# A recommendation network on one core: statistics of parts 0 to 14 aggregated during the last part's gather, and batches kept in natural order so that the sigmoid writes a flat row

## The chip, the core and the metric

The kernel runs on one core of a Trainium2 chip. Its engines are TensorE (PE, with its weight loads as PEld), VectorE (DVE), ScalarE (ACT), GpSimd (POOL) and SyncE (SP, which issues plain transfers). The metric is the time of one execution on the device in microseconds; before the change the median of three runs is 583.62 us (583.38 to 583.76).

## What is computed

The reference is a small recommendation network over a batch of 2048, with 13 dense inputs and 26 indices into 26 tables of 12500 rows of 64 floats:

```python
def _bn(x, g, b):
    m = x.mean(axis=0); v = x.var(axis=0)
    return g * (x - m) * jax.lax.rsqrt(v + EPS) + b
x = dense_inputs                                   # (2048, 13)
for W, b, g, be in bot:                            # 13 -> 512 -> 256 -> 64
    x = _bn(jax.nn.relu(x @ W + b), g, be)
embs = table rows picked by the indices            # (2048, 26, 64)
T = jnp.concatenate([embs, x[:, None, :]], axis=1) # (2048, 27, 64)
Z = jnp.einsum('bnd,bmd->bnm', T, T)
R = jnp.concatenate([x, upper triangle of Z], axis=1)   # 64 + 351
for W, b, g, be in top:                            # 415 -> 512 -> 256 -> 1
    h = _bn(jax.nn.relu(h @ W + b), g, be)
return jax.nn.sigmoid(h)
```

Every `_bn` needs the mean and the variance of a feature over the whole batch, so no layer behind it can start before the last batch member has passed the layer ahead of it.

## The kernel before

Five engine programs are written out by hand in `rec_program`, one function for each engine, and they are tied by semaphores. The order of the work on an engine is the order of its code.

**Loading and the bottom network** (first 80 us). SP loads indices, dense inputs and weights. Features lie on partitions and the batch along the free dimension, in 4 chunks of 512. The three bottom layers run on TensorE; ScalarE does bias and relu; VectorE takes statistics. `bn_stats` writes 6 numbers for a block of the batch, and `bn_aggr` (function `aggregate`, L743) makes one mean and one variance out of all blocks of a feature block.

**The gather loop** (parts 0 to 14 of 16). The batch is cut into 16 parts of 128. For each part GpSimd issues 26 indirect transfers (L320), each of which fetches 128 table rows into the tile `emb`; 3 slots of it alternate. TensorE transposes what landed (L441), VectorE copies it to `TT` (L853), TensorE multiplies each batch member's 27 vectors with each other (L455), VectorE and ScalarE copy the results to `Zs` (L254, L280), and TensorE applies the first top layer (L466, L469). ScalarE makes relu twice (L646, L648), VectorE takes `bn_stats` of each of the 4 feature blocks (L864) into `stats["top", 0]`, which has room for 16 tuples of 6 numbers for each block.

**The last part** (code from L474 for TensorE, L653 for ScalarE, L871 for VectorE). It is gathered in two halves of 64 members (L331), in groups of 8, 4 and 1 pairs of tables. The halves are handled with rearranged code: `last_transposes` (L479), `last_lower` (VectorE copies to `TT`, L267 and L269), `last_z` (L493), `last_take` (L254), `last_layer0` (L504, L507), `last_pre0` (VectorE copy, L886) and `last_back` (a transposition back, L516), `last_relu` (L892), and `last_stats` (L872). VectorE's order of the code matters here:

```python
last_lower(1, 0)
last_pre0(0)
...
last_stats(0); last_stats(2)
last_pre0(1)
aggregate("top", 0, (0, 2))
last_relu(1)
last_stats(1); last_stats(3)
layer1("top", (1, 3))      # begins with aggregate of blocks 1 and 3
```

`keep_clock(n, bank)` (L351) issues n matmuls on a tile of zeros; 15 of them stand between the last transposition back and the second top layer.

**The second top layer** (`layer1`): after the aggregation VectorE and ScalarE work out the scale of each feature (L756 to L737, with the square root on ScalarE, L588), fold it into the weights `w1_scaled` as a high part (L767 on VectorE, L599 on ScalarE) and a low part (L772), and TensorE runs 96 matmuls of 512 columns (L393, L399). TensorE waits ahead of the first of them for GpSimd's four subtractions too (`last_lo`, L340), and later for the low parts and for `shift_w` (L783).

**The output**: logits (L554), their mean and mean square (L690, L569, L694, L572), the scale, and a sigmoid (L699) into the tile `prob`, which SP writes out (L302). The host gives indices and dense inputs so arranged that a chunk holds the batch as (64 units, 8) with the two axes exchanged; the sigmoid's output pattern undoes that: it writes `prob` with a step of 8 floats.

Of the kernel before, what the change touches and what calls it, by code (L numbers as in the profile page):

```python
# [39 lines left out]
ACT = mybir.ActivationFunctionType  # L40

P = 128
B = 2048
# [4 lines left out]
DENSE = 13  # L48
H0, H1 = 512, 256
K0, K1 = H0 // P, H1 // P  # L50
EPS = 1e-5

QUAD = 32
NQ = P // QUAD
ZC = 7
UNIT = P // 2
PARTS = B // (2 * UNIT)
SLOTS = 3
LOOPS = (PARTS - 1) // SLOTS
LAST = PARTS - 1  # L60
# [3 lines left out]
TP = NF // 2  # L64
# [4 lines left out]
CHUNK = 512  # L69
CHUNKS = B // CHUNK  # L70
CU = CHUNK // UNIT
PW = NF
# [22 lines left out]
def rec_program(nc, idx, table, dense_t, params, identity, bw0, bw1, bw2, tw0x, twx, tw1, out):  # L95
    ctx = ExitStack()
    with ctx:
        def sb(name, shape, dt=F32):
            return ctx.enter_context(nc.sbuf_tensor(name, shape, dt))
# [4 lines left out]
        def sem(name):  # L104
            return ctx.enter_context(nc.semaphore(name))
# [20 lines left out]
        h0_part = sb("h0_part", [P, K0, 2 * UNIT])  # L126
# [11 lines left out]
        twx_sb = sb("twx_sb", [P, H0])  # L138

        stats = {("bot", 0): sb("stats_b0", [P, K0, CHUNKS, 6]), ("bot", 1): sb("stats_b1", [P, K1, CHUNKS, 6]),  # L140
                 ("bot", 2): sb("stats_b2", [P, 1, CHUNKS, 6]), ("top", 0): sb("stats_t0", [P, K0, PARTS, 6]),
                 ("top", 1): sb("stats_t1", [P, K1, CHUNKS, 6])}
        norm = {key: sb("norm_%s%d" % key, [P, 10, K0]) for key in
                [(n, l) for n in ("bot", "top") for l in range(3)]}
        moments = {key: sb("moments_%s%d" % key, [P, K0, 2]) for key in stats}
# [9 lines left out]
        logits = sb("logits", [P, CHUNK])  # L155
# [1 line left out]
        neg_mean = sb("neg_mean", [P, 1])  # L157
        logit_sq = sb("logit_sq", [P, CHUNK])
        sq_sum = sb("sq_sum", [P, 1])
        prob = sb("prob", [P, UNIT, CU])  # L160


        tr_bank = [ps("tr_bank%d" % k, [P, GROUP * P]) for k in range(2)]
# [32 lines left out]
        top0_stats = sem("top0_stats")  # L196
# [3 lines left out]
        w1_lo = {net: sem("w1_lo_" + net) for net in ("bot", "top")}  # L200
        shift_summed = {net: sem("shift_summed_" + net) for net in ("bot", "top")}

        last_transposed = sem("last_transposed")
        last_tt_v = sem("last_tt_v")
        last_tt_a = sem("last_tt_a")
# [30 lines left out]
        stored = sem("stored")  # L236

        def p_col(net, what, layer):
            at, width = PARAMS[net, what, layer]
            return par[:, at:at + width]  # L240
# [21 lines left out]
        def last_tt(copy, h, g, f):  # L262

            nb, n0 = len(last_blocks(g)), 2 * LAST_GROUPS[g][0]
            src = last_tr_bank[g][f * D:(f + 1) * D, 0:nb * P].rearrange("p (j e b) -> p j e b", j=nb, e=2)
            if g == len(LAST_GROUPS) - 1:
                return copy(TT[0:D, h, :, n0:n0 + 2].rearrange("p b e -> p e b"), src[:, 0, :, :])  # L267
            dst = TT[0:D, h, :, n0:n0 + 4 * nb].rearrange("p b (j n) -> p j n b", n=4)
            return copy(dst[:, :, 2 * f:2 * f + 2, :], src)  # L269
# [6 lines left out]
        def last_columns(h):  # L276
            return slice(LAST * 2 * UNIT + h * UNIT, LAST * 2 * UNIT + (h + 1) * UNIT)
# [7 lines left out]
        @block.sync  # L285
        def _(sp):

            sp.dma_start(idx_raw[:, FIRST_COLS], idx[:, FIRST_COLS]).then_inc(first_idx_loaded, 16)
            sp.dma_start(idx_raw[:, LATER_COLS], idx[:, LATER_COLS]).then_inc(idx_loaded, 16)
            sp.dma_start(dense_sb[:, :], dense_t).then_inc(bottom_loaded, 16)  # L290
            sp.dma_start(bw0_sb[:, :], bw0).then_inc(bottom_loaded, 16)
            sp.dma_start(par[:, :], params).then_inc(bottom_loaded, 16)
            sp.dma_start(w1_sb["bot"][:, :, :], bw1.rearrange("(k p) n -> p k n", p=P)).then_inc(bw1_loaded, 16)
            for dup in range(2):
                sp.dma_start(bw2_sb[:, :, dup * D:(dup + 1) * D],
                             bw2.rearrange("(k p) n -> p k n", p=P)).then_inc(bw1_loaded, 16)
            sp.dma_start(ident[:, :], identity).then_inc(ident_loaded, 16)
            sp.dma_start(tw0_sb[:, :, :], tw0x).then_inc(top_loaded, 16)
            sp.dma_start(twx_sb[:, :], twx).then_inc(top_loaded, 16)
            sp.dma_start(w1_sb["top"][:, :, :], tw1.rearrange("(k p) n -> p k n", p=P)).then_inc(top_loaded, 16)  # L300
            sp.wait_ge(prob_ready, 1)
            sp.dma_start(out, prob[0:P:QUAD, :, :].rearrange("p a b -> p (a b)")).then_inc(stored, 16)  # L302
            sp.wait_ge(stored, 16)


# [271 lines left out]
        def _(act):  # L577
# [28 lines left out]
            for n in range(CHUNKS * K0):  # L606
                ch, o = divmod(n, K0)
# [22 lines left out]
            with act.Fori(0, LOOPS) as it:  # L630
                for s in range(SLOTS):
                    i = it * SLOTS + s

                    for h in range(2):
                        half = slice(h * D, (h + 1) * D)
                        last = nc.scalar.activation(TT[half, 0, :, NF:V].rearrange("p b v -> p (b v)"),
                                                    x_all[half, bass.ds(i * (2 * UNIT) + h * UNIT, UNIT)],
                                                    ACT.Copy)
# [14 lines left out]
            for h in range(2):  # L653
                last = nc.scalar.activation(TT[0:D, h, :, NF:V].rearrange("p b v -> p (b v)"),
                                            x_all[0:D, last_columns(h)], ACT.Copy)
# [6 lines left out]
            for h in range(2):  # L662
# [10 lines left out]
                for f in range(2):  # L673
                    last = nc.scalar.activation(h0_part[:, 2 * f, h * UNIT:(h + 1) * UNIT],
                                                l0_bank[2][:, f * UNIT:(f + 1) * UNIT], ACT.Relu,
                                                bias=p_col("top", "b", 0)[:, 2 * f:2 * f + 1])
                last.then_inc(last_relu_a, 1)

            for o, relu in ((0, last_relu_a), (2, last_relu_a), (1, last_relu_v), (3, last_relu_v)):
# [16 lines left out]
            std("top", 2, out_bank[2][:, 0:1], sqmean_done, 1)  # L696

            act.wait_ge(coef_ready["top", 2], 1)
            nc.scalar.activation(prob[:, :, :].rearrange("p b u -> p u b"),  # L699
                                 logits[:, :].rearrange("p (u b) -> p u b", u=CU), ACT.Sigmoid,  # L700
                                 scale=norm["top", 2][:, 8, 0:1],
                                 bias=norm["top", 2][:, 9, 0:1]).then_inc(prob_ready, 1)

# [2 lines left out]
        def _(dve):  # L706
# [33 lines left out]

            def aggregate(net, layer, blocks):
                for k in blocks:
                    last = nc.vector.bn_aggr(moments[net, layer][:, k, :],  # L743
                                             stats[net, layer][:, k, :, :].rearrange("p a b -> p (a b)"))
                return last

            def coefficients(net, layer, scale_weights=None, blocks=None):


                v = norm[net, layer]  # L750
                w = layer_width(net, layer)
                step = chain(bn_step[net, layer], 0)

                step(aggregate(net, layer, range(w) if blocks is None else blocks))
                mean, var = moments[net, layer][:, 0:w, 0], moments[net, layer][:, 0:w, 1]
                step(nc.vector.tensor_scalar_add(v[:, 0, 0:w], var, EPS))  # L756
                scale_of(net, layer, step)
                if scale_weights:
                    scale_weights()
                step(nc.vector.tensor_tensor(v[:, 7, 0:w], v[:, 8, 0:w], mean, ALU.mult))  # L760
                nc.vector.tensor_tensor(v[:, 9, 0:w], p_col(net, "beta", layer), v[:, 7, 0:w],
                                        ALU.subtract).then_inc(coef_ready[net, layer], 1)
# [61 lines left out]
            for n in range(CHUNKS * K0):  # L824
                ch, o = divmod(n, K0)
# [10 lines left out]
            for k in range(K1):  # L836
                last = nc.vector.tensor_scalar_mul(w2_scaled[:, k, :], bw2_sb[:, k, :], norm["bot", 1][:, 8, k:k + 1])
# [31 lines left out]


            def last_stats(o):  # L871
                nc.vector.bn_stats(stats["top", 0][:, o, LAST, :], h0_part[:, o, :]).then_inc(top0_stats, 1)  # L872

            def last_lower(h, g):
                dve.wait_ge(last_transposed, h * len(LAST_GROUPS) + g + 1)
                last_tt(nc.vector.tensor_copy, h, g, 0).then_inc(last_tt_v, 1)

            def last_take(h):
                for y in range(2):
                    dve.wait_ge(last_z_done, h * 2 + y + 1)  # L880
                    take_z(nc.vector.tensor_copy, z_bank[y], h, (0, 1), y * RX // 2,
                           (y + 1) * RX // 2).then_inc(last_taken_v, 1)

            def last_pre0(h):
                dve.wait_ge(last_l0, h * 2 + 2)
                nc.vector.tensor_copy(pre0[:, h, P:HALF], l0_bank[1][:, 0:P]).then_inc(pre0_v, 1)  # L886
# [11 lines left out]
                last_lower(0, g)  # L898
            last_take(0)
            last_lower(1, 0)  # L900
            last_pre0(0)
            last_lower(1, 1)
            last_lower(1, 2)
# [2 lines left out]

            dve.wait_ge(last_relu_a, 2)
            last_stats(0)
            last_stats(2)
            last_pre0(1)  # L910
            dve.wait_ge(top0_stats, LAST * K0 + 2)
            aggregate("top", 0, (0, 2))
            last_relu(1)
            dve.wait_ge(last_relu_v, 2)
            last_stats(1)
            last_stats(3)

# [78 lines left out]
```

## Time and profile before

| | us |
|---|---|
| median of 3 runs (lowest, highest) | 583.62 (583.38, 583.76) |
| profiled execution, its own time | 583.09 |
| its span (first to last instruction) | 581.0 |
| GpSimd busy | 396.2 (68%) |
| TensorE busy / weight loads | 368.5 (63%) / 278.4 (48%) |
| VectorE busy | 238.6 (41%) |
| ScalarE busy | 190.0 (33%) |

The time lies 2.09 us above the span in this execution. A busy share is a mean over the whole program; what bounds a stage has to be read from that stage. The times in the rows are microseconds from the span's start unless marked ns.

### The profile page before, as it was taken

How to read it: one execution, taken by the hardware profiler on the slowest of the kernel's cores; microseconds unless marked ns; L12 is line 12 of the kernel's file. 1: busy time of each engine (PE TensorE's matmuls, PEld its weight loads, DVE VectorE, ACT ScalarE, POOL GpSimd, SP SyncE). 2: the span in 40 equal slices, each digit the busy share in tenths (PEclk: the TensorE clock that was granted, in tenths of full speed). 3: DMA queues.
4: the chain of work that ended last, by engine and by line, in shares of the span. 5: the costliest groups of instructions: out<-in, count | busy, mean ns of one | idle time of the engine just before them, and what ended most of it. 6: DMA issues, size and time to landing. Idle time of an engine off the chain costs nothing.

```text
span 581.0 us, 13877 instructions
## 1 busy us (share of the span) xinstructions
PE 368.5 (63%) x5806; PEld 278.4 (48%) x5827; DVE 238.6 (41%) x640; ACT 190.0 (33%) x509; POOL 396.2 (68%) x426
## 2 busy tenths in 40 slices
PE   6959768678678282735637281735637281767895
PEld 2328437466477161533526171533535170656682
DVE  5772354644634242424223242424234142453622
ACT  4742145425325050413214050413213050454223
POOL 5777777777777777777777777777777777771100
PEclk9999888687587666685859576575859575788998
DMA  8212122222222122222122221212222221220000
GB/s 245 53 26 28 25 29 28 28 29 28 30 28 28 27 28 29 29 27 29 25 29 30 27 29 26 29 27 28 30 29 27 28 27 26 30 27 9 2 0 1
DMA packets 15895, 18.30 MB, mean 31 GB/s; under 512 B 7614, under 2 KB 8894, under 8 KB 15695
## 3 DMA queue, kind: packets, MB, share of 16 engines
q0 software_dynamic: 13312, 13.66, 18.2%
q1 hardware_dynamic: 2524, 3.72, 1.9%
q8 instruction: 53, 0.87, 0.6%
q14 instruction: 6, 0.05, 0.0%
HBM read 17.34 MB, written 0.01 MB: 30 GB/s over the span
## 4 chain that ended last, share of the span: by engine, by line
POOL 66%; issue 22%; PE 7%; DVE 2%; ACT 2%; DMA 1%; POOLq 0%; DVEq 0%; ACTq 0%
POOL emb L320 63%; POOL emb L331 3%; PE l_bank L393 3%; PE l_bank L399 1%; PE l_bank L507 1%; ACT Zs L280 1%; DMA emb<-table,stage 0%; DVE moments_top L743 0%; PE l_bank L554 0%; DMA idx_raw<-idx 0%; PE l_bank L504 0%; PE tr_bank L479 0%; ACT prob L699 0%; DVE stats_t L872 0%; ACT norm_top L588 0%
## 5 line engine op out<-in xcount | busy, mean ns | idle before, releaser
L320 POOL DMA_INDIRECT emb<-table,stage x390 | 369.3, 947 | 121.6 <-issue 118.5
L280 ACT ACTIVATE Zs<-z_bank 27x112 f32<-27x112 f32 (+3 forms) x272 | 92.3, 339 | 209.6 <-PE z_bank L455 203.9
L441 PE MATMUL tr_bank<-ident,emb 128*128 128x128 f32 x195 | 39.7, 331 | 138.6 <-DMA emb<-table,stage 115.2
L254 DVE COPY Zs<-z_bank 27x112 f32<-27x112 f32 (+3 forms) x272 | 88.8, 326 | 47.9 <-PE z_bank L455 42.8
L469 PE MATMUL l_bank<-Zs,tw_sb 128*128 128x128 f32 x840 | 106.2, 279 | 0.0
L469 PEld LDWEIGHTS l_bank<-Zs,tw_sb 128*128 128x128 f32 x840 | 101.9, 197 | 0.0
L853 DVE COPY TT<-tr_bank 128x512 f32<-128x512 f32 (+1 forms) x60 | 55.7, 972 | 108.4 <-PE tr_bank L441 108.0
L441 PEld LDWEIGHTS tr_bank<-ident,emb 128*128 128x128 f32 x195 | 25.7, 162 | 151.0 <-issue 104.7
L455 PE MATMUL z_bank<-TT 64*27 64x26 f32 x3840 | 59.9, 220 | 30.6 <-issue 19.3
L455 PEld LDWEIGHTS z_bank<-TT 64*27 64x27 f32 x3840 | 54.4, 137 | 38.4 <-issue 36.1
L864 DVE BATCH_NORM_STATS2 stats_t<-h_part 128x128 f32 x60 | 17.7, 295 | 111.3 <-ACT hidden_hi L648 111.3
L646 ACT ACTIVATE h_part<-l_bank,par 128x128 f32<-128x128 f32 x60 | 22.0, 367 | 92.2 <-PE l_bank L469 92.2
L351 PE MATMUL tr_bank<-idle_operand 128*128 128x512 bf16 x95 | 41.6, 605 | 5.4 <-issue 5.4
L393 PE MATMUL l_bank<-hidden_hi,w_hi 128*128 128x512 f32 x64 | 26.5, 415 | 7.5 <-DVE w_hi L767 7.5
L409 PE MATMUL l_bank<-hidden,bw_sb 13*128 13x512 f32 x32 | 27.7, 1061 | 5.4 <-DMA par<-params 5.4
L466 PE MATMUL l_bank<-x_all,twx_sb 128*128 x120 | 27.2, 311 | 5.6 <-ACT Zs L280 5.4
L331 POOL DMA_INDIRECT emb<-table,stage x26 | 24.6, 944 | 7.9 <-issue 7.9
L466 PEld LDWEIGHTS l_bank<-x_all,twx_sb 128*128 128x128 f32 x120 | 20.0, 210 | 17.7 <-issue 17.7
L393 PE MATMUL l_bank<-hidden_lo,w_hi 128*128 128x512 f32 x64 | 26.0, 406 | 0.0
L351 PEld LDWEIGHTS tr_bank<-idle_operand 128*128 128x128 bf16 x112 | 13.7, 136 | 22.1 <-issue 20.7
L648 ACT ACTIVATE hidden_hi<-l_bank,par 128x128 f32 x60 | 21.5, 359 | 0.0
L409 PEld LDWEIGHTS l_bank<-hidden,bw_sb 13*128 13x128 f32 x32 | 10.5, 330 | 21.0 <-issue 15.1
(120 smaller groups left out, 276.0 us busy)
## 6 DMA issues: line engine op xcount, KB each, us to landing
emb<-table,stage POOLq DMA_INDIRECT x416, 2.7
tw_sb<-tw0x SPq DMA_DIRECT2D x1, 1792.0 KB, 8.7
bw_sb<-bw SPq DMA_DIRECT2D x1, 512.0 KB
tw_sb<-tw SPq DMA_DIRECT2D x1, 512.0 KB, 11.5
twx_sb<-twx SPq DMA_DIRECT2D x1, 256.0 KB, 9.7
idx_raw<-idx SPq DMA_DIRECT2D x1, 169.0 KB, 2.8
bw_sb<-bw SPq DMA_DIRECT2D x2, 64.0 KB
hidden<-dense_t SPq DMA_DIRECT2D x1, 104.0 KB
```

The costliest lines, as they stand in the source:

```text
L254: last = copy(dst, src[:, :, ZC * q:ZC * q + w])
L280: return nc.scalar.activation(dst, src, ACT.Copy)
L320: pool.indirect_dma_start(out=emb[:, s, k, h, :], out_offset=None, in_=table, in_offset=bass.IndirectOffsetOnAxis(ap=stage[:, s, col:col + ...
L331: pool.indirect_dma_start(out=emb_last[:, h, k, :], out_offset=None, in_=table, in_offset=bass.IndirectOffsetOnAxis(ap=stage[:, LAST_SLOT, ...
L351: nc.tensor.matmul(bank[:, :], idle_operand[:, 0:P], idle_operand[:, :], start=True, stop=True)
L393: nc.tensor.matmul(bank, w1_scaled["hi"][:, k, o * P:(o + 1) * P], hidden0[part][:, k, ch * CHUNK:(ch + 1) * CHUNK], start=(n == 0 and par ...
L409: nc.tensor.matmul(bank, bw0_sb[:, o * P:(o + 1) * P], dense_sb[:, ch * CHUNK:(ch + 1) * CHUNK], start=True, stop=True).then_inc(mm_done[" ...
L441: tr = nc.tensor.transpose(tr_bank[g % 2][:, c * P:(c + 1) * P], emb[:, s, k, :, :].rearrange("p h d -> p (h d)"), ident[:, :])
L455: mm = nc.tensor.matmul(bank[QUAD * j:QUAD * j + V, x * ZM:(x + 1) * ZM], one, one[:, 1:V], start=True, stop=True)
L466: nc.tensor.matmul(acc, twx_sb[:, cols], x_all[:, bass.ds(i * (2 * UNIT), 2 * UNIT)], start=True, stop=False)
L469: mm = nc.tensor.matmul(acc, tw0_sb[:, c, cols], Zs[:, c, :], start=False, stop=(c == ZC - 1))
L853: nc.vector.tensor_copy(TT[:, 0, :, n0:n0 + w].rearrange("p b n -> p n b"), tr_bank[g % 2][:, 0:w * UNIT].rearrange("p (n b) -> p n b", n= ...
```

## The change

Two things are changed. First, the statistics of the first top layer over parts 0 to 14 are aggregated on their own, in a new piece of VectorE code that stands between `last_lower(1, 0)` and `last_pre0(0)`: a memset of the count 1920, four `bn_aggr` over 15 tuples each, and a multiplication of the variances by 1920. The result is a tuple (count, mean, count times variance) for each feature block in the new tile `merged`, beside which `bn_stats` of the last part writes its 6 numbers. The two later `aggregate` calls of this layer read these 9 numbers instead of 96. Second, the host arranges indices and dense inputs in natural order, so that the sigmoid reads and writes flat rows.

```diff
-  ("bot", 2): sb("stats_b2", [P, 1, CHUNKS, 6]), ("top", 0): sb("stats_t0", [P, K0, PARTS, 6]),
+  ("bot", 2): sb("stats_b2", [P, 1, CHUNKS, 6]), ("top", 0): sb("stats_t0", [P, K0, LAST, 6]),
+  merged = sb("merged", [P, K0, 9])
-  prob = sb("prob", [P, UNIT, CU])
+  prob = sb("prob", [P, CHUNK])
...
-  sp.dma_start(out, prob[0:P:QUAD, :, :].rearrange("p a b -> p (a b)")).then_inc(stored, 16)
+  sp.dma_start(out, prob[0:P:QUAD, :]).then_inc(stored, 16)
...
-  nc.scalar.activation(prob[:, :, :].rearrange("p b u -> p u b"),
-                       logits[:, :].rearrange("p (u b) -> p u b", u=CU), ACT.Sigmoid,
+  nc.scalar.activation(prob[:, :], logits[:, :], ACT.Sigmoid,
...
   for k in blocks:
-      last = nc.vector.bn_aggr(moments[net, layer][:, k, :],
-                               stats[net, layer][:, k, :, :].rearrange("p a b -> p (a b)"))
+      tuples = (merged[:, k, :] if (net, layer) == ("top", 0)
+                else stats[net, layer][:, k, :, :].rearrange("p a b -> p (a b)"))
+      last = nc.vector.bn_aggr(moments[net, layer][:, k, :], tuples)
...
-  nc.vector.bn_stats(stats["top", 0][:, o, LAST, :], h0_part[:, o, :]).then_inc(top0_stats, 1)
+  nc.vector.bn_stats(merged[:, o, 3:9], h0_part[:, o, :]).then_inc(top0_stats, 1)
...
   last_lower(1, 0)
+  dve.wait_ge(top0_stats, LAST * K0)
+  nc.vector.memset(merged[:, :, 0:1], float(LAST * 2 * UNIT))
+  for o in range(K0):
+      last = nc.vector.bn_aggr(merged[:, o, 1:3],
+                               stats["top", 0][:, o, :, :].rearrange("p a b -> p (a b)"))
+  last.then_inc(earlier_stats, 1)
+  dve.wait_ge(earlier_stats, 1)
+  nc.vector.tensor_scalar_mul(merged[:, :, 2:3], merged[:, :, 2:3],
+                              float(LAST * 2 * UNIT)).then_inc(earlier_stats, 1)
   last_pre0(0)
...
   last_pre0(1)
+  dve.wait_ge(earlier_stats, 2)
   dve.wait_ge(top0_stats, LAST * K0 + 2)
   aggregate("top", 0, (0, 2))
...
-  dense_t = get("r_dense_inputs").reshape(CHUNKS, UNIT, CU, DENSE).transpose(3, 0, 2, 1).reshape(DENSE, B)
-  idx = get("r_sparse_inputs").reshape(CHUNKS, UNIT, CU // 2, 2, TP, 2)
-  idx = idx.transpose(5, 1, 0, 2, 4, 3).reshape(P, PARTS * PW)
+  dense_t = get("r_dense_inputs").T
+  idx = get("r_sparse_inputs").reshape(PARTS, 2, UNIT, TP, 2)
+  idx = idx.transpose(4, 2, 0, 3, 1).reshape(P, PARTS * PW)
```

Where the new piece stands in VectorE's order: between the copy of the first group of the second half's transposes (`TT<-tr_bank 64x4x2x64`) and the copy of the first half's layer output (`pre<-l_bank`). Before:

```order
L269 COPY TT<-tr_bank 64x4x2x64
L886 COPY pre<-l_bank 128x128
L269 COPY TT<-tr_bank 64x2x2x64
L267 COPY TT<-z_bank 64x2x64
L892 TENSOR_SCALAR h_part<-l_bank,par 128x64 x2
```

Now:

```order
L271 COPY TT<-tr_bank 64x4x2x64
L904 MEMSET merged 128x4
L906 BN_AGGR merged<-stats_t 128x2 x4
L910 TENSOR_SCALAR merged<-merged 128x4
L888 COPY pre<-l_bank 128x128
L271 COPY TT<-tr_bank 64x2x2x64
```

Six instructions are added ahead of the copy `pre<-l_bank`; nothing else of this piece has moved.

The second place, also on VectorE, is the end of the last part, from the last statistics to the first step of the scale. Before:

```order
L872 BN_STATS stats_t<-h_part 128x6 x2
L886 COPY pre<-l_bank 128x128
L743 BN_AGGR moments_top<-stats_t 128x2 x2
L892 TENSOR_SCALAR h_part<-l_bank,par 128x64 x2
L872 BN_STATS stats_t<-h_part 128x6 x2
L743 BN_AGGR moments_top<-stats_t 128x2 x2
L756 TENSOR_SCALAR norm_top<-moments_top 128x4
```

Now:

```order
L874 BN_STATS merged<-h_part 128x6 x2
L888 COPY pre<-l_bank 128x128
L746 BN_AGGR moments_top<-merged 128x2 x2
L894 TENSOR_SCALAR h_part<-l_bank,par 128x64 x2
L874 BN_STATS merged<-h_part 128x6 x2
L746 BN_AGGR moments_top<-merged 128x2 x2
L758 TENSOR_SCALAR norm_top<-moments_top 128x4
```

The order is the same; the two pairs of `BN_AGGR` read `merged` (9 numbers) in place of `stats_t` (96 numbers).

## Rows read from the trace of the kernel before

**Rows 1.** The page: the chain that ended last, shares of the span.

```profile
POOL 66%; issue 22%; PE 7%; DVE 2%; ACT 2%; DMA 1%; POOLq 0%; DVEq 0%; ACTq 0%
```

**Rows 2.** Chain in order of time, from 538 us (start, us, what).

```profile
538.50 0.49 DVE stats_t L872 x2
...
539.30 0.94 DVE moments_top L743 x2
```

**Rows 3.** Timeline of VectorE, 520 to 543 us (start, us, engine, line, operation [idle before]).

```profile
521.40 1.16 DVE L269 COPY TT<-tr_bank 64x512 f32<-64x512 f32 x1 [1.47 <-PE tr_bank L479]
528.30 0.29 DVE L886 COPY pre<-l_bank 128x128 f32<-128x128 f32 x1 [5.74 <-PE l_bank L507]
...
540.16 0.41 DVE L892 TENSOR_SCALAR h_part<-l_bank,par 128x64 f32<-128x64 f32 x2
...
541.12 1.03 DVE L743 BATCH_NORM_AGGREGATE moments_top<-stats_t 128x2 f32<-128x96 f32 x2
542.19 0.17 DVE L756 TENSOR_SCALAR norm_top<-moments_top 128x4 f32<-128x4 f32 x1
```

**Rows 4.** Timeline of TensorE, 520 to 544.1 us.

```profile
520.25 1.11 PE L479 MATMUL tr_bank<-ident,emb 128*128 128x128 f32 x4 [3.91 <-DMA emb<-table,stage]
...
528.19 0.44 PE L479 MATMUL tr_bank<-ident,emb 128*128 128x128 f32 x2
...
539.36 0.33 PE L516 MATMUL l_bank<-ident,pre 128*128 128x128 f32 x1 [0.42 <-DVE pre L886]
539.74 3.19 PE L351 MATMUL z_bank<-idle_operand 128*128 128x512 bf16 x14
544.02 0.47 PE L393 MATMUL l_bank<-hidden_hi,w_hi 128*128 128x512 f32 x1 [1.10 <-DVE w_hi L767]
```

**Rows 5.** Timeline of VectorE: a pair of aggregations over 24 numbers.

```profile
568.22 0.39 DVE L743 BATCH_NORM_AGGREGATE moments_top<-stats_t 128x2 f32<-128x24 f32 x2
```

**Rows 6.** Timeline of GpSimd and ScalarE between 540 and 543 us.

```profile
540.99 0.87 POOL L340 TENSOR_TENSOR hidden_lo<-h_part,hidden_hi 128x128 fp32r<-128x128 f32 x2 [1.23 <-ACT hidden_hi L681]
542.25 0.30 ACT L588 ACTIVATE norm_top<-moments_top,eps_col 128x4 f32<-128x4 f32 x1 [1.14 <-DVE moments_top L743]
```

**Rows 7.** Timeline of ScalarE at the end.

```profile
577.50 1.30 ACT L699 ACTIVATE prob<-logits,norm_top 128x512 f32<-128x512 f32 x1
```

**Rows 8.** Groups of ScalarE by form (count, busy us, mean ns, idle before).

```profile
L625 ACT ACTIVATE x_all<-x_all,norm_bot 128x2048 f32<-128x2048 f32 x1 | 2.1, 2095 | 1.3 <-DVE norm_bot L761 1.3
L280 ACT ACTIVATE TT<-tr_bank 64x512 f32<-64x512 f32 x2 | 2.3, 1174 | 1.3 <-PE tr_bank L479 1.3
L280 ACT ACTIVATE TT<-tr_bank 64x256 f32<-64x256 f32 x2 | 1.4, 695 | 0.9 <-PE tr_bank L479 0.9
L588 ACT ACTIVATE norm_top<-moments_top,eps_col 128x4 f32<-128x4 f32 x1 | 0.3, 297 | 1.1 <-DVE moments_top L743 1.1
L694 ACT ACTIVATE logit_sq<-logits,neg_mean 128x512 f32<-128x512 f32 x1 | 0.7, 721 | 0.7 <-DVE neg_mean L938 0.7
L690 ACT ACTIVATE logits<-l_bank,bias_top 128x512 f32<-128x512 f32 x1 | 0.7, 687 | 4.2 <-PE l_bank L554 4.2
```

**Rows 9.** Timeline of GpSimd: the last gather, and the longest one of the loop.

```profile
523.74 0.95 POOL L331 DMA_INDIRECT emb<-table,stage  x1 [0.30 <-issue]
40.74 1.25 POOL L320 DMA_INDIRECT emb<-table,stage  x1 [0.30 <-issue]
```

**Rows 10.** Time to landing of the gather issued at 523.74.

```profile
DMA to landing us min/median/max: 2.7/2.7/2.7
```

**Rows 11.** Timeline of 35.6 to 37.2 us, VectorE beside a gather.

```profile
35.75 0.94 POOL L320 DMA_INDIRECT emb<-table,stage  x1 [0.30 <-issue]
36.35 0.34 DVE L756 TENSOR_SCALAR norm_bot<-moments_bot 128x4 f32<-128x4 f32 x1
```

**Rows 12.** Stretches: us, PE, PEld, DVE, ACT, POOL busy (x), granted clock, DMA, GB/s.

```profile
520.00:526.00 6.00, 5.53 (x41) 4.85 (x44) 1.16 (x1) 1.40 (x3) 3.77 (x4) 0.50 0.21 30
544.00:566.00 22.00, 21.98 (x98) 18.14 (x99) 8.69 (x19) 5.13 (x9) 0.00 (x0) 1.00 0.00 1
```

More of the change, by code:

```diff
@@ L201, in rec_program @@
         shift_summed = {net: sem("shift_summed_" + net) for net in ("bot", "top")}
+        earlier_stats = sem("earlier_stats")
         last_transposed = sem("last_transposed")
```

## The prediction

> **What bounds the kernel now.** I read the chain that ended last first, because it says which engine's work would have to shrink. Two thirds of it is GpSimd, and most of the rest is GpSimd's own gap between two gathers [rows 1]: up to about 517 us the kernel is a row of 416 gathers, and nothing that VectorE or ScalarE does there is on the path. The change touches none of those gathers. What counts is the tail behind the last landing that the path waits for: TensorE stands idle for 3.91 us until it comes, just ahead of 520.25, and reaches the last gathered rows at 528.19 [rows 4]. So I next read the chain in order of time at the end of the last part. The reader is to see in it that VectorE leads there: statistics at 538.50, a copy, a pair of aggregations [rows 2], then relu, statistics and a second pair of aggregations, back to back [rows 3]. Only behind these come the scale, the scaled weights and, at 544.02, the first matmul of the second top layer, which waited 1.10 us for VectorE's weights [rows 4]. From there TensorE runs without a gap to 566 us [rows 12]. The last stage is a straight line as well: the sigmoid at 577.50 [rows 7], and nothing behind it but the store, for which SP waits on the sigmoid. So both things that the change shortens lie on the path, each as a short piece of a long program. A measurement of this kernel can tell some 0.2%, that is 1.17 us, from no change; the bound for "faster" is 583.62 - 1.17 = 582.45.
>
> **First term: the aggregation.** A pair of `bn_aggr` over 96 numbers each takes 1.03 us [rows 3]; a pair over 24 numbers takes 0.39 [rows 5]. That is (1.03 - 0.39)/72 = 8.9 ns for each further number of a pair. Over 9 numbers a pair takes 0.39 - 15 x 0.0089 = 0.26 us by this line. Bounds: not more than the 24-number pair, 0.39, and not less than nothing; 0.26 is taken since the line is extended only by 15 numbers from a measured point.
>
> The two pairs are worth different amounts. The first one stands ahead of `last_relu`, which also waits for TensorE's second transposition back. That one runs 539.36 + 0.33 = 539.69 [rows 4]. With the aggregation ending at about 539.30 + 0.26 = 539.56, VectorE has to wait for it, and the relu starts at some 539.73 in place of 540.16 [rows 3]: 0.43 us, although the pair itself got 0.7 us cheaper. This is what is late next at that place. The second pair is bare: its result goes to the square root (542.25) [rows 6] and to L756 (542.19) [rows 3], so it gives the whole 1.03 - 0.26 = 0.77. Together 1.20 us, if all that follows moves with it.
>
> Does it? TensorE has to be free. Behind the transposition it works off 15 matmuls on zeros, of which 14 are recorded over 3.19 us from 539.74 [rows 4]; with the last one's length of 0.38 they stand (3.19 - 0.38)/13 = 0.216 apart, the last starts at 542.55, and the next matmul finds its place at 542.77. The scaled weights would now let it start at 544.02 - 1.20 = 542.82. So the filler hides nothing yet, but it is only 0.05 us from being the next bound. Were the modelled end, 542.93, the limit, the term would be 1.09. GpSimd's four subtractions also stand ahead of the first matmul; their last pair ends at 540.99 + 0.87 = 541.86 [rows 6] and starts from the same relu, so it moves forward by 0.43 to 541.43: not a bound. The low weights, the shift and the relu of the layer keep their distances, since they are released by the same VectorE chain or by TensorE itself. **Term: -1.20, bounds -1.09 and, with 0.39 for a pair, -(0.43 + 0.64) = -1.07.**
>
> **The added piece.** At its place VectorE ends a copy at 521.40 + 1.16 = 522.56 and then sits idle for 5.74 us until 528.30, waiting for TensorE [rows 3]. What is put there is four aggregations over 90 numbers, a memset and a small multiplication. By the line above the four cost 2 x (0.39 + 66 x 0.0089) = 1.95 us, the two others 0.17 each as the nearest small operation (L756) [rows 3]; 2.3 us in all, done at about 524.9. The statistics that it waits for are VectorE's own, of part 14, and stand ahead of it in VectorE's order, so the wait is over when it comes. Queued behind it are the copy `pre` and all of the last part; TensorE is the only one that waits for that copy, and it comes 3.4 us later than the piece ends. Cost: 0. The cover is TensorE's layer on the first half; were it gone, the 2.3 us would be bare. The added wait for `earlier_stats` ahead of the first pair was met 14 us earlier: 0.
>
> One resource is new beside this piece: GpSimd is still issuing gathers, the last one at 523.74, which lands at 523.74 + 2.7 = 526.44 [rows 9, 10]. TensorE comes for it at 528.19 [rows 4], so there is 1.75 us of slack. What a gather loses beside VectorE is bounded by the slowest of the loop, 1.25 us against 0.95 [rows 9]: 0.3 us for each of the two or three under way in these 2.3 us, inside the slack. Cost 0, and 0 at both ends. The Trainium skill, SBUF — State Buffer, section "SBUF: two separate sides", speaks against this change: it describes the port pair that VectorE and GpSimd share as an exclusive lock, under which descriptors for a gather cannot be written while certain VectorE operations run. This case has a row that looks like that lock from the other side: L756 over 4 numbers took 0.34 us beside a gather that ended at 36.69, exactly when it did [rows 11], and 0.17 without one [rows 3]. By the skill's rule, read at its worst, the sum would lose 0.55 us; rival 3 works this out from rows.
>
> The same lock could meet L756 in the tail: it would now come at about 540.99, while GpSimd subtracts until 541.43. But the reciprocal behind it also waits for the square root, which ends at 542.55 - 1.20 = 541.35 [rows 6], 0.1 ahead of GpSimd. I put 0 here, with 0.1 as the upper bound.
>
> **Second term: the sigmoid.** It takes 1.302 us over 512 columns, written with a step of 8 floats [rows 7]. Flat ones of this size take 0.687 and 0.721 [rows 8]. The strided copies to `TT` show where the difference comes from: 1174 ns for 512 and 695 for 256 columns, that is 1.87 ns a column, where flat ones go from 297 ns (4 columns) to 721 (512), 0.835 a column [rows 8]. The sigmoid takes both scale and bias from a tile; so does L625, 2095 ns over 2048 columns, which leaves 2095 - 2048 x 0.835 = 385 ns as its fixed part. Then the flat sigmoid takes 385 + 512 x 0.835 = 813 ns, and the one of now comes out at (1302 - 385)/512 = 1.79 ns a column, close to the other strided ones. **Term: 0.813 - 1.302 = -0.49.** Bounds: -0.62 (if it were as the 687 ns row), and 0 (if the sigmoid as a function, and not the step, is what costs). I take -0.49 as the row nearest in kind has two operands too. Nothing runs beside it, and the store moves with it. The Trainium skill, ScalarE: Activation LUTs, in its section "Step-by-step: what each stage is for", says that each element costs the same whatever the function; no row here shows another sigmoid, so this speaks only to the bound of 0.
>
> **The host's order and the tiles.** Gathers, loads and the store keep number and shape; only which table rows come together changes: 0, with the scatter of landing times as noise. Tiles behind `stats_t0` move by a few bytes: 0.
>
> **Sum.** -1.20 - 0.49 = -1.69. The profiled execution's span goes from 581.0 to 579.3 and its own time from 583.09 to 581.40; the median of the runs lies 0.53 above that execution, and I carry it over: 583.62 - 1.69 = 581.93, say 581.9. Its own bounds are 581.8 (-1.20 - 0.62) and 582.1 (-1.07 - 0.49).
>
> **Rivals.**
> 1. *The aggregations do not bring the start of the layer forward.* Either the time of `bn_aggr` is not in its numbers, or TensorE's start is held by something that I have not seen. Against it: 24 and 96 numbers differ by a factor of 2.6 in time, and TensorE's wait names VectorE. It leaves 583.62 - 0.49 = 583.13. Chance 0.08.
> 2. *The sigmoid is slow as a function.* For it: no flat sigmoid is in the trace. Against it: its price for a column is that of the strided copies. 583.62 - 1.20 = 582.42, on the edge of what can be told. Chance 0.06.
> 3. *The new piece holds up the gathers.* If GpSimd could write nothing for all of its 2.3 us, the last gather would land at 528.74, 0.55 after TensorE wants it: 582.48. Against it: at most 0.3 was ever lost beside VectorE. Chance 0.04. The lock of the port pair that the Trainium skill describes in SBUF — State Buffer, read as lasting for the whole piece, would be such a hold-up.
> 4. *Slower: the clock.* From 520 to 526 us TensorE was granted 0.50, its 1.2 GHz level, behind the 3.91 us in which it had nothing to do [rows 4]; from 544 to 566 it had 1.00, 2.4 GHz [rows 12]. If the shifted tail fell into such a stretch of 6 us inside the second top layer, 3 us of its work would be lost: 583.62 - 1.69 + 3.0 = 584.93. It decides from 2.86 us lost (1.69 + 1.17), a half-clock stretch of 5.7 us. Against it: the idle time ahead of the layer gets shorter, 1.1 us to nearly none, and the filler stays. Chance 0.05.
> 5. *Both terms shrink or are eaten by scatter of the landings*, for reasons that the trace does not show, to 582.5 or more. Chance 0.05.
>
> **How the numbers follow.** The forecast has 0.72. Faster by over 0.2% are the forecast and half of rival 2: 0.75. Within 0.2% are rival 1, the other half of 2, 3 and 5: 0.20. Slower is rival 4: 0.05. The range reaches from 581.5 (the lower bound less 0.3 of scatter, the runs shown spreading over 0.38) to 583.2, which takes in rivals 1 to 3.
>
> **What would show it.** Right: `BATCH_NORM_AGGREGATE` over 9 numbers at 0.26 to 0.30 us a pair; VectorE idle for about 0.1 us ahead of the second relu; the first L393 matmul some 1.2 us earlier, with its wait for VectorE down to about zero; the new piece between 522.6 and 525 with idle time of over 3 us behind it; the sigmoid at 0.81 us. Wrong: an idle time or a late landing ahead of the second half's transposes; a clock below 1.00 behind 544; a sigmoid still at 1.3; TensorE's filler ending after the weights are ready.

## The result and the profile after

| | us |
|---|---|
| before, 6 runs of this comparison | 583.52 (582.23 to 583.76) |
| changed, 6 runs | 581.22 (580.6 to 581.63) |
| ratio | 0.9964, 95% interval 0.9953 to 0.9974 |
| profiled execution of the changed kernel: own time, span | 581.63, 579.8 |

The gain of the medians is 2.30 us where 1.69 was forecast; the time lies 0.28 us below the range. The interval of the ratio leaves room for anything from 1.5 to 2.7 us. The profiled executions show less: the changed one's own time is 1.46 us shorter (583.09 to 581.63), its span 1.2 us; the other 0.26 lies outside the span. 2.30 and 1.2 cannot both be the worth of the change, and the study is about what lies between them.

First the two terms. VectorE's timeline of the changed kernel, the added piece and the end of the last part (start, us, line, operation, [idle before]), answering to [rows 3]:

```profile
521.12 1.17 DVE L271 COPY TT<-tr_bank 64x512 f32<-64x512 f32 x1 [1.51 <-PE tr_bank L481]
522.13 0.54 DVE L906 BATCH_NORM_AGGREGATE merged<-stats_t 128x2 f32<-128x90 f32 x1
522.24 0.06 DVE L904 MEMSET merged<- 128x4 f32 x1
522.60 1.33 DVE L906 BATCH_NORM_AGGREGATE merged<-stats_t 128x2 f32<-128x90 f32 x3
523.97 0.41 DVE L910 TENSOR_SCALAR merged<-merged 128x4 f32<-128x4 f32 x1
527.06 0.29 DVE L888 COPY pre<-l_bank 128x128 f32<-128x128 f32 x1 [2.69 <-PE l_bank L509]
...
539.65 0.25 DVE L746 BATCH_NORM_AGGREGATE moments_top<-merged 128x2 f32<-128x9 f32 x2
540.16 0.47 DVE L894 TENSOR_SCALAR h_part<-l_bank,par 128x64 f32<-128x64 f32 x2 [0.25 <-PE l_bank L518]
540.66 0.48 DVE L874 BATCH_NORM_STATS2 merged<-h_part 128x6 f32<-128x128 f32 x2
541.18 0.26 DVE L746 BATCH_NORM_AGGREGATE moments_top<-merged 128x2 f32<-128x9 f32 x2
541.48 0.46 DVE L758 TENSOR_SCALAR norm_top<-moments_top 128x4 f32<-128x4 f32 x1
541.98 0.18 DVE L733 RECIPROCAL norm_top<-norm_top 128x4 f32<-128x4 f32 x1
```

The added piece is done at 524.38 and followed by 2.69 us of idle time. A pair of aggregations takes 0.25 and 0.26 us, and in front of the relu VectorE now waits 0.25 us for TensorE. TensorE's timeline at the same place, for [rows 4], and GpSimd's, for [rows 6]:

```profile
519.97 1.11 PE L481 MATMUL tr_bank<-ident,emb 128*128 128x128 f32 x4 [3.94 <-DMA emb<-table,stage]
...
539.79 0.33 PE L518 MATMUL l_bank<-ident,pre 128*128 128x128 f32 x1 [0.43 <-DVE pre L888]
539.95 3.40 PE L353 MATMUL z_bank<-idle_operand 128*128 128x512 bf16 x15
543.36 0.47 PE L395 MATMUL l_bank<-hidden_hi,w_hi 128*128 128x512 f32 x1
...
541.05 0.87 POOL L342 TENSOR_TENSOR hidden_lo<-h_part,hidden_hi 128x128 fp32r<-128x128 f32 x2 [0.86 <-ACT hidden_hi L683]
```

From the start of the last transposition back (L516 before, L518 now) to the first matmul of the second top layer it was 544.02 - 539.36 = 4.66 us; it is 543.36 - 539.79 = 3.57. The term is 1.09. The wait of 1.10 us for VectorE's weights is gone from the row. The sigmoid, for [rows 7]:

```profile
576.82 0.81 ACT L701 ACTIVATE prob<-logits,norm_top 128x512 f32<-128x512 f32 x1
```

It went from 1.30 to 0.81, and everything between the first of those matmuls and the sigmoid takes what it took: 577.50 - 544.02 = 33.48 before, 576.82 - 543.36 = 33.46 now. So the profile holds 1.09 + 0.49 + 0.02 = 1.60 us of gain, and takes 0.4 back: the last transposition back stands at 539.79 instead of 539.36, although the awaited gather landed 0.28 us earlier (519.97 against 520.25). Stretches of both kernels show what happened (columns as in [rows 12]; the granted clock is the third from the end). Changed:

```profile
518.00:524.00 6.00, 4.03 (x26) 3.13 (x28) 4.38 (x14) 2.89 (x8) 4.47 (x6) 0.50 0.18 26
534.00:538.00 4.00, 4.00 (x45) 3.83 (x40) 0.00 (x0) 0.28 (x1) 0.00 (x0) 0.57 0.00 0
```

Before:

```profile
518.00:524.00 6.00, 3.53 (x23) 2.85 (x26) 3.00 (x9) 3.19 (x9) 4.48 (x6) 0.62 0.20 26
534.00:538.00 4.00, 3.19 (x51) 2.93 (x53) 0.47 (x3) 0.97 (x5) 0.00 (x0) 1.00 0.00 0
```

In this execution TensorE was granted half its clock a second time, around 534 to 538 us, while it computed the last half's first top layer; in the profiled execution of the kernel before it was not. The start of that layer and its first 28 matmuls on `Zs`, before and then changed:

```profile
534.81 0.44 PE L504 MATMUL l_bank<-twx_sb,x_all 128*64 128x128 f32 x4 [2.71 <-ACT Zs L280]
535.05 1.73 PE L507 MATMUL l_bank<-tw_sb,Zs 128*64 128x128 f32 x28
...
533.57 0.44 PE L506 MATMUL l_bank<-twx_sb,x_all 128*64 128x128 f32 x4 [2.72 <-ACT Zs L282]
533.81 2.84 PE L509 MATMUL l_bank<-tw_sb,Zs 128*64 128x128 f32 x28
```

From the start of this layer (534.81 before, 533.57 changed) to the start of the last transposition back it took 4.55 us before and 6.22 now, 1.67 more. From the second half's first transposes to the start of this layer it took 14.56 us before and 13.60 now, 0.96 less: the earlier stretch at half clock ended sooner. With the landing 0.28 earlier that is 1.67 - 0.96 - 0.28 = 0.43, the whole of what the profile takes back.

### The profile page after: what moved, and what is told of

The parts are those of the page before. It is cut to its first block, busy times and chain, and to the rows that moved or that the text cites. A ratio compares the mean times of both kernels' runs of the same rounds, so it can differ in the third digit from the quotient of the medians.

```text
span 579.8 us, 13905 instructions
## 1 busy us (share of the span) xinstructions
PE 373.9 (64%) x5827; PEld 276.7 (48%) x5827; DVE 239.1 (41%) x646; ACT 189.4 (33%) x509; POOL 395.8 (68%) x426
## 4 chain that ended last, share of the span: by engine, by line
POOL 66%; issue 22%; PE 7%; ACT 1%; DVE 1%; DMA 1%; POOLq 0%; DVEq 0%; ACTq 0%
POOL emb L322 63%; POOL emb L333 3%; PE l_bank L395 3%; PE l_bank L509 1%; PE l_bank L401 1%; ACT Zs L282 1%; PE z_bank L353 1%; DMA emb<-table,stage 0%; PE l_bank L556 0%; DMA idx_raw<-idx 0%; PE l_bank L506 0%; PE tr_bank L481 0%; PE l_bank L518 0%; PE tr_bank L353 0%; ACT logit_sq L696 0%
## 5 line engine op out<-in xcount | busy, mean ns | idle before, releaser
L353 PE MATMUL tr_bank<-idle_operand 128*128 128x512 bf16 x112 | 48.5, 604 | 0.0
```

The source lines that it names most:

```text
L353: nc.tensor.matmul(bank[:, :], idle_operand[:, 0:P], idle_operand[:, :], start=True, stop=True)
```

## The experiments

Three theories. **1:** the two terms, 1.6 us, are all, and 2.30 is scatter of the runs. **2:** the change moves the half-clock stretches to a cheaper place. **3:** the natural order of the batch shortens gathers or landings.

**The changed kernel once more.** No edit.

> The changed kernel once more, beside its parts. Theory 1 (the two terms and nothing else): from the last transposition back to the first matmul of the second top layer 3.57 us as in the first profile (4.66 before), sigmoid 0.81, together 1.58 us, and the runs lie 1.6 us below the kernel before within 0.3. Theory 2 (the change also moves TensorE's half-clock stretch in the tail to a cheaper place): the gain stays above 2.0 us and the profiles show the half-clock stretch between 519 and 540 us at other places than before. Theory 3 (the natural order of the batch shortens the gathers or their landings): as theory 2 in time, but the gain shows in the time at which the last awaited gather lands.

581.78 us (580.83 to 582.39, 11 runs) against 583.33 (582.17 to 584.25, 33 runs): ratio 0.9975, interval 0.9966 to 0.9984, a gain of 1.55 us (0.9 to 2.0 by the interval). The profile has 543.26 - 539.69 = 3.57 and a sigmoid of 0.81 again. Theory 1 fits within 0.1; theories 2 and 3 asked for more than 2.0.

**The aggregation alone.** Host order, `prob` and sigmoid as before, the rest as in the change.

> Only the aggregation is changed; batch order and strided sigmoid as before. Theory 1: 1.1 us faster than before. Theory 2: 1.5 to 1.9 us faster, with the half-clock stretch moved as in the changed kernel. Theory 3: 1.1 us faster.

582.43 us (581.36 to 583.03), ratio 0.9986 (0.9977 to 0.9995): 0.90 us faster where theory 1 said 1.1 (the interval reaches from 0.3 to 1.3), with 543.31 - 539.74 = 3.57. Its half-clock stretches lie as in the changed kernel's profile, and yet it doesn't gain 1.5.

**The flat sigmoid alone.** `merged` and the added piece taken out again, host order and sigmoid as in the change.

> Only the batch order and the flat sigmoid are changed; aggregation as before. Theory 1: 0.49 us faster, sigmoid 0.81 us. Theory 2: 0.5 us faster. Theory 3: 0.9 to 1.2 us faster.

582.91 us (581.77 to 583.97), ratio 0.9994 (0.9985 to 1.0003): 0.42 us, which is not distinct from none by itself but is what the row says (0.81 us). Without the aggregation its profile too shows the second half-clock stretch (0.57 in 534 to 538), so the second stretch does not need the added piece.

**The batch order alone.**

```diff
-  dense_t = get("r_dense_inputs").reshape(CHUNKS, UNIT, CU, DENSE).transpose(3, 0, 2, 1).reshape(DENSE, B)
+  dense_t = get("r_dense_inputs").T
```

(and `idx` alike.)

> Indices and dense inputs in natural order as in the change, but the sigmoid still writes with a step of 8 floats, so that the output comes out in another order. Theories 1 and 2: the time of before within 0.2 us, sigmoid 1.30 us. Theory 3: 0.4 to 0.7 us faster.

583.21 us (582.33 to 583.87), ratio 1.0002 (0.9993 to 1.0011), sigmoid 1.30. The order costs and gives nothing that can be told. The interval's lower end, 0.4 us faster, still touches theory 3; the gathers settle it. The last one starts between 523.24 and 524.00 us in the eleven profiles with the natural order and between 523.40 and 523.74 in the three with the old one, and the median time to landing is 2.7 or 2.8 us in all of them: theory 3 falls.

Up to the sigmoid this program and the one before it, the flat sigmoid alone, are the same. Yet TensorE's clock in 534 to 538 us was 1.00 in this profile and 0.57 in that one. So the second stretch comes and goes with the same work.

**Is the cover real?** The added piece stands in front of the first pair of aggregations instead:

```diff
-  dve.wait_ge(top0_stats, LAST * K0)
-  nc.vector.memset(merged[:, :, 0:1], float(LAST * 2 * UNIT))
...
   last_pre0(0)
...
   last_pre0(1)
+  dve.wait_ge(top0_stats, LAST * K0)
+  nc.vector.memset(merged[:, :, 0:1], float(LAST * 2 * UNIT))
...
   dve.wait_ge(earlier_stats, 2)
```

> The added piece (memset, four aggregations over 90 numbers, multiplication) is moved from behind the copy of the second half's first group to just ahead of the first pair of aggregations, where nothing covers it. From the pieces' durations in the changed kernel's profile (1.8 us from the first aggregation's start to the end of the last, and the multiplication) the first matmul of the second top layer should come 1.8 to 2.1 us later, 5.4 to 5.7 us behind the last transposition back, and the whole gain of the aggregation be lost: about 583.6 us. If the piece had a cost at its place in the changed kernel already, less than 1.8 us would be lost.

583.42 us (582.59 to 584.08, 10 runs), ratio 0.9997 (0.9988 to 1.0006): the whole gain is gone, that of the sigmoid too. TensorE's row:

```profile
545.48 0.47 PE L395 MATMUL l_bank<-hidden_hi,w_hi 128*128 128x512 f32 x1 [1.69 <-DVE w_hi L769]
```

545.48 - 540.22 = 5.26 us behind the last transposition back, 1.69 more than 3.57 and 0.60 more than the 4.66 of the kernel before, which is about what the sigmoid gives. I had expected 1.8 to 2.1; the 0.25 us in which VectorE had waited for that transposition absorb part. The two together, 1.94, lie in the range that stood for a piece without cost at its place in the change.

**Is the filler the next bound?** The changed kernel with fewer matmuls on zeros ahead of the second top layer:

```diff
-  keep_clock(15, z_bank[0])
+  keep_clock(8, z_bank[0])
   layer1("top")
```

> The changed kernel with 8 in place of 15 matmuls on zeros ahead of the second top layer. If the filler is now the bound by itself, the first matmul comes up to 0.2 us earlier. If VectorE's chain ends at the same moment (weights' first half at 543.20, matmul 543.36 in the profile), it stays at 3.5 us behind the last transposition back, as with 15: no change in time within 0.2 us, unless the clock falls behind the longer idle time, which would cost 1 us or more.

581.80 us (581.25 to 582.5, 10 runs), ratio 0.9972 (0.9963 to 0.9982): the time of the changed kernel. The row says who holds the start:

```profile
543.59 0.47 PE L395 MATMUL l_bank<-hidden_hi,w_hi 128*128 128x512 f32 x1 [1.51 <-DVE w_hi L769]
```

543.59 - 540.02 = 3.57 as with 15. The clock does not fall behind the idle 1.51 us (1.00 in 544 to 566), and shortening the filler alone gives nothing. With 15 the filler ends at 539.95 + 3.40 = 543.35 and the matmul starts at 543.36, so filler and VectorE end together; that shortening VectorE's chain alone would give nothing either follows from this row and was not run.

**What made VectorE's chain 0.1 us longer than forecast?** GpSimd's four subtractions are left out of the kernel with 8 fillers.

```diff
-  pool.wait_ge(last_hi, n + 1)
...
-  pool.tensor_tensor(hidden0["lo"][:, o, part], h0_part[:, o, :], hidden0["hi"][:, o, part],
-                     ALU.subtract).then_inc(last_lo, 1)
...
-  pe.wait_ge(last_lo, K0)
+  pe.wait_ge(last_hi, K0)
```

> The kernel with 8 fillers, and GpSimd's four subtractions of the last part left out (the low parts of the last 128 batch members keep the bottom network's values, so that part of the second top layer is computed with other numbers; TensorE waits for the high parts instead). Theory S (VectorE's multiplication behind the second pair of aggregations takes 0.46 us in place of 0.17, and the second relu pair 0.48 in place of 0.42, because GpSimd is subtracting at that time): they fall back to 0.17 and 0.42, and the first matmul of the second top layer comes 3.45 us behind the last transposition back in place of 3.57. Rival N (the 0.46 belongs to the new place of the tile or to the instruction ahead of it): 0.46 stays.

```profile
540.21 0.48 DVE L888 TENSOR_SCALAR h_part<-l_bank,par 128x64 f32<-128x64 f32 x2 [0.25 <-PE l_bank L512]
541.54 0.17 DVE L752 TENSOR_SCALAR norm_top<-moments_top 128x4 f32<-128x4 f32 x1
542.00 0.18 DVE L727 RECIPROCAL norm_top<-norm_top 128x4 f32<-128x4 f32 x1 [0.29 <-ACT norm_top L584]
```

Half right. The step at L756 (L758 after the change) falls from 0.46 to 0.17 as soon as GpSimd is silent, and ScalarE's root is the reciprocal's releaser again; but the relu pair keeps its 0.48. A row from the uncovered piece bears on that: there the relu pair follows VectorE's own work instead of a wait for TensorE, and it takes 0.43.

```profile
542.33 0.43 DVE L894 TENSOR_SCALAR h_part<-l_bank,par 128x64 f32<-128x64 f32 x2
```

So the longer relu pair goes with the wait for TensorE, not with GpSimd. The first matmul comes 543.38 - 539.85 = 3.53 us behind the transposition, 0.04 earlier and not 0.12. The time of 581.97 us (7 runs; ratio 0.9970, 0.9959 to 0.9981) cannot tell 0.04.

**Are the half-clock stretches behind the scatter?** In the nine profiles so far the granted clock was 0.50 to 0.72 in 518 to 524 us. In 534 to 538 it was 0.57 to 0.62 in seven of them and 1.00 in two (the kernel before and the batch order alone). All six profiles with the aggregation are among the seven, and one of the three without it: whether the aggregation makes the second stretch more frequent is open. In the changed kernel and in the kernel before, TensorE is given zeros to multiply where it waits:

```diff
   last_z(0)
+  keep_clock(14, tr_bank[1])
...
   last_z(1)
-  keep_clock(5, tr_bank[1])
+  keep_clock(15, tr_bank[1])
```

> The changed kernel with TensorE kept at work in the two places of the last part where it waits: 14 more matmuls on zeros behind the first half's products and 15 in place of 5 behind the second half's. Theory A (the half-clock stretches between 518 and 538 us are behind TensorE's idle time, cost 0.5 to 1.8 us, and are a source of the scatter): granted clock 1.00 throughout 516 to 544, from the first half-B transpose to the last transposition back 18.6 us or less in place of 19.5 to 19.8, and 0.7 to 1.5 us faster than the changed kernel. Theory B (the path there is held by the landing of the last gathers, not by the clock): the clock rises but the time stays within 0.3 us.

> The same fillers in the kernel before. Theory A: 0.5 to 1.5 us faster than before, and the difference to the changed kernel with fillers is the two terms, 1.6 us, with a smaller scatter than the 2 us that the kernel before shows over 33 runs. Theory B: the time of before.

| kernel | runs | us | ratio to before |
|---|---|---|---|
| changed, both fillers | 5 | 578.83 (578.55 to 579.01) | 0.9921 (0.9907 to 0.9934) |
| before, both fillers | 5 | 580.64 (580.1 to 580.73) | 0.9950 (0.9937 to 0.9964) |

The changed kernel with fillers, same stretches as above:

```profile
518.00:524.00 6.00, 6.00 (x66) 4.09 (x63) 5.52 (x18) 4.20 (x13) 4.49 (x5) 1.00 0.22 29
534.00:538.00 4.00, 3.57 (x43) 2.49 (x40) 1.75 (x9) 1.63 (x7) 0.86 (x2) 1.00 0.01 4
```

Both gain more than theory A had put as its most: 3.0 and 2.7 us. The clock is 1.00, and from the first transposes of the second half to the last transposition back it takes

```profile
520.09 0.66 PE L481 MATMUL tr_bank<-ident,emb 128*128 128x128 f32 x4
...
536.80 0.33 PE L518 MATMUL l_bank<-ident,pre 128*128 128x128 f32 x1 [0.43 <-DVE pre L889]
```

16.7 us, where the nine profiles without new fillers show 19.1 to 20.1; in the kernel before with fillers it is 16.4. The difference of the two filled kernels, 1.81 us, is the change under a steady clock: 1.6 by the rows. The last gather has become a member of the path there:

```profile
523.28 2.93 DMA emb<-table,stage
526.21 0.04 issue
526.25 0.32 PE z_bank L481
```

**One filler at a time, and both again**, in the changed kernel:

> The changed kernel with only the 14 matmuls on zeros behind the first half's products. Theory A: the stretch at 0.50 between 517 and 524 us is gone, and of the 3.0 us that both fillers gave, the larger part comes: about 1.5 to 2 us, 579.8 to 580.3. If the later stretch (534 to 538) is only what the earlier one leaves behind, it goes too and all 3.0 us come.

> The changed kernel with only 15 in place of 5 matmuls on zeros behind the second half's products. Theory A: the stretch at 0.50 between 534 and 538 us is gone and the one between 517 and 524 stays: 0.8 to 1.3 us faster than the changed kernel, about 580.6.

> The kernel with both fillers once more, on the chip of its parts. Theory A: 578.8 us within 0.3, the highest run at most 1 us above the lowest, while the kernel before spreads over 2 us.

Beside 583.61 us of the kernel before (582.59 to 584.99, 14 runs), the first filler alone gave 580.59 (578.98 to 580.74, 6 runs; ratio 0.9941, 0.9927 to 0.9956), the second alone 581.21 (580.14 to 581.61, 5 runs; 0.9957, 0.9944 to 0.9970), both 578.89 (578.81 to 579.18, 5 runs; 0.9918, 0.9905 to 0.9931). With the first alone the later stretch at half clock is still there:

```profile
534.00:538.00 4.00, 4.00 (x43) 3.38 (x39) 0.26 (x2) 1.05 (x5) 0.00 (x0) 0.62 0.00 0
```

and with the second alone it is gone, while the earlier one stays:

```profile
518.00:524.00 6.00, 3.59 (x26) 2.70 (x28) 4.14 (x14) 3.05 (x9) 4.48 (x6) 0.53 0.18 25
534.00:538.00 4.00, 3.76 (x63) 3.23 (x59) 0.64 (x3) 1.31 (x5) 0.28 (x1) 1.00 0.00 0
```

So the stretches go separately. Against 581.8 the parts give 1.2 and 0.6 us, each less than I had put (1.5 to 2 and 0.8 to 1.3), and add up to less than the 2.9 of both. Reckoned from the kernel before in this comparison, less 1.6 for the change, they give 1.4 and 0.8 of 3.1: the same picture. Why they don't add is open: one profile for each kernel doesn't tell how often a stretch falls where. The fillers did not prevent every fall either: in the profile of the repeated run with both, the clock was 0.66 in 516 to 519 and 0.77 in 519 to 522 while zeros were multiplied,

```profile
516.00:519.00 3.00, 3.00 (x27) 1.27 (x27) 2.82 (x13) 2.85 (x13) 2.39 (x3) 0.66 0.23 28
519.00:522.00 3.00, 3.00 (x15) 1.40 (x15) 1.00 (x4) 1.17 (x4) 2.09 (x4) 0.77 0.20 27
522.00:525.00 3.00, 3.00 (x51) 2.71 (x53) 2.58 (x7) 1.05 (x2) 1.88 (x2) 1.00 0.17 29
```

and was back at 1.00 when the real layer ran. There the zeros themselves stood on the path; the chain in order of time between 518 and 522 us reads

```profile
517.85 3.25 PE tr_bank L353 x9
521.10 0.44 PE tr_bank L481 x4
```

and its real transposes start at 520.94, where the nine profiles without new fillers have 519.81 to 520.54. This execution took 578.98 us all the same.

The filled kernel spreads over 0.37 to 0.46 us in its two sets of 5 runs, the kernel before over 2.1, 1.9 and 2.4 in sets of 33, 20 and 14. Five runs always spread less than thirty; but the standard deviations, which don't grow with the number, are 0.18 us over the 10 filled runs and 0.55 over the 73 runs of the kernel before. With one filler alone they are 0.67 (first, 6 runs) and 0.56 (second, 5 runs), and in the kernel before with both 0.28 (5 runs). Most of the scatter lies inside the span: the spans alone deviate by 0.49 over the 67 runs of the kernel before that list them, and by 0.18 over the 10 filled ones. So the scatter goes when both waits are filled, as far as 5 to 10 runs tell. That a slower run is slower by such a stretch was not seen run by run, since each kernel has one profile.

## Why the prediction was right and wrong

- **The second pair of aggregations, -0.77:** right to 0.01. The line through 24 and 96 numbers gave 0.26 us for a pair over 9, and it was 0.26.
- **The first pair, -0.43, capped by the transposition back:** right. The relu starts 0.37 us behind that transposition's start, before 0.80, and VectorE shows the idle time, forecast as about 0.1 us, as 0.25.
- **What follows it unchanged:** two small misses. The relu pair takes 0.47 in place of 0.41, and everything behind its start comes 0.06 later. GpSimd is not the reason (0.48 without its subtractions). Its first instruction is now released by TensorE; where it is not, with the piece uncovered, the pair takes 0.43. And the multiplication at L756 met GpSimd's subtraction, where I had put 0 with a bound of 0.1; it cost 0.04, by the left-out subtractions. -0.43 - 0.77 + 0.06 + 0.04 = -1.10, measured -1.09, where -1.20 was forecast.
- **The filler "hides nothing yet, but is only 0.05 us from being the next bound":** it ends at the same moment as VectorE's chain. The bound of 1.09 came out by luck, not for the reason given: with 8 fillers the start is the same.
- **The added piece, 0:** right. The four aggregations took 1.8 us where 1.95 was worked out, and 2.69 us of idle time are left behind the piece where "over 3" was; moved to an uncovered place it costs 1.69.
- **The sigmoid, -0.49:** right, 0.81 us against 0.813. Rival 2 is out.
- **Host order, 0:** right (ratio 1.0002).
- **Rival 3, held-up gathers:** not seen; the last gather took 0.94 us.
- **Rival 4, the clock:** its mechanism exists, at another place and with less of a price: 1.67 us in the profiled execution, where 3.0 was put. The second half-clock stretch fell into 534 to 538 us, not into the second top layer, where the clock was 1.00. The flat sigmoid alone shows it too, so it does not need the aggregation; whether it comes more often with it is open.
- **The step that failed** is the one from the sum to the range: "the lower bound less 0.3 of scatter, the runs shown spreading over 0.38". The terms of the sum stand, 1.6 us by the rows for 1.69. The allowance of 0.3 is what was mis-sized: three runs within 0.38 us do not bound a kernel whose runs have a standard deviation of 0.55. The changed kernel's own two medians are 581.22 over 6 runs and 581.78 over 11; over all 17 it is 581.61, within the range, and over all 73 runs the kernel before has 583.36. The first six runs lay low. The difference over all runs, 1.75 us, is 0.06 from the sum of 1.69, which is luck in part, as the rows give 1.6. I had a row that pointed at the source: the granted clock of 0.50 in 520 to 526 [rows 12] lay on the path, and I used it to price a rival, not as a source of scatter in both kernels.

## What to carry to other kernels

A reduction at the end of a long loop can be cut in two where the tool that merges the parts accepts a summary of the earlier ones; its worth is read from the instruction in front of it and behind it: the first pair gave 0.43 of its 0.77 us because another engine, TensorE, was late next. Before giving a range of half a microsecond, look for stretches on the path at the lower clock: they scatter the time of the same program, and zeros multiplied in the waits (here 24 more matmuls) took out more time, 2.9 us, than the change under study.

## What the runs showed of the hardware

- ScalarE wrote 512 columns with a step of 8 floats at 1.30 us and flat at 0.81, the same function with the same operands.
- `bn_aggr` over 9, 24, 90 and 96 numbers: pairs at 0.26 and 0.39, the last three of four over 90 at 1.33, a pair over 96 at 1.03 us: some 9 ns for each further number of a pair.
- A small VectorE multiplication (4 numbers) was held until GpSimd's subtraction ended: 0.46 us beside it and 0.17 without. Beside a gather it was held only in some places. Started 0.53 to 0.55 us into the last gather (0.94 us long), the added one took 0.39 to 0.41 us in four profiles and ended with it; in the changed kernel's own, 523.97 + 0.41 = 524.38 = 523.44 + 0.94. Started 0.35, 0.49, 0.76 or 0.79 us into it, in four other profiles, it took 0.17 to 0.18. The kernel before has one started 0.60 us into a gather that was held, 0.34 us, until the gather ended [rows 11]. The rows for 0.35 (changed, both fillers), 0.49 (the aggregation alone) and 0.79 (the second filler alone):

```profile
523.63 0.17 DVE L911 TENSOR_SCALAR merged<-merged 128x4 f32<-128x4 f32 x1
523.89 0.17 DVE L911 TENSOR_SCALAR merged<-merged 128x4 f32<-128x4 f32 x1
524.40 0.17 DVE L910 TENSOR_SCALAR merged<-merged 128x4 f32<-128x4 f32 x1
```

The Trainium skill, SBUF — State Buffer, section "SBUF: two separate sides", describes an exclusive lock of the port pair that the two engines share. The held multiplications agree with it; the last three rows say that not every moment of a gather holds the lock, and no gather became longer in the changed kernel's tail.
